# Moving the rounding of two quantised rows from VectorE to ScalarE in a pipelined tail

## What was changed

The scaling and the rounding of z leave VectorE for two ScalarE instructions, placed after the fourth GELU and ahead of the SiLU table load. The second rounding step of the inner row leaves VectorE for ScalarE, in two halves behind the third and the fourth SiLU. The constant gets a second column with the negative value, and VectorE's counts and waits follow. The limit to 127 is no longer applied in the second steps.

```diff
@@ -305,7 +305,7 @@
     ibT = sb("ibT", [P, F // P, P], BF16)
     bz = [sb(f"bz{u}", [P, D // BLOCK], F32) for u in range(4)]
     bi = [sb(f"bi{u}", [P, F // BLOCK], F32) for u in range(4)]
-    magic = sb("magic", [P, 1], F32)
+    magic = sb("magic", [P, 2], F32)
     warm = sb("warm", [P, 3], F32)
     xcol = sb("xcol", [P, C, P], F32)
     assert place[0] <= aux and aux + C * F * 2 + F * 4 <= 229368, (place[0], aux)
@@ -530,7 +530,7 @@
     HH = F // 2
     HT = HH // P
     ALLX = 4 * (NOUT + 4)
-    CA, CB, CC = 4, 3, 3
+    CA, CB, CC = 3, 3, 3
 
     def passes(engine, body):
 
@@ -592,7 +592,8 @@
 
     def tail_dve(v):
         v.wait_ge(s_x, ALLX)
-        v.memset(magic[:, :], MAGIC).then_inc(s_mg, 1)
+        v.memset(magic[:, 1:2], -MAGIC)
+        v.memset(magic[:, 0:1], MAGIC).then_inc(s_mg, 1)
 
         def body(t, slot, stages):
             a, i, c, d, e = t + 1, t, t - 1, t - 2, t - 3
@@ -611,13 +612,11 @@
             def quantise_z():
 
                 v.wait_ge(s_t1, a + 1)
+                at_least(v, s_qz, a - 1)
                 own_a(v.tensor_reduce(sa[:, 0:1], bz_t[:, :], AX.X, ALU.max, apply_absolute_value=True))
                 own_a(v.tensor_scalar(sa[:, 1:2], sa[:, 0:1], 1e-5, 1.0 / 127.0, ALU.max, ALU.mult))
                 v.tensor_scalar(sa[:, 4:5], sa[:, 1:2], wmean[:, 0:1], None, ALU.mult)
                 own_a(v.reciprocal(sa[:, 2:3], sa[:, 1:2]))
-                own_a(v.tensor_scalar(tq[:, :], bz_t[:, :], sa[:, 2:3], MAGIC, ALU.mult, ALU.add))
-                at_least(v, s_t3, a)
-                v.tensor_scalar(qz[:, :], tq[:, :], MAGIC, 127.0, ALU.subtract, ALU.min).then_inc(s_qz, 1)
 
             def gelu_max(k):
                 v.wait_ge(s_ge, HC * i + k + 1)
@@ -628,6 +627,8 @@
             if "B" in stages:
                 for k in range(HC):
                     v.wait_ge(s_hp, HC * i + k + 1)
+                    if k == 0:
+                        at_least(v, s_qh, 2 * i)
                     hk = hh[:, k * D:(k + 1) * D]
                     v.scalar_tensor_tensor(hk, bh[k % 2][:, :], sb2[:, 4:5], b1b[:, k * D:(k + 1) * D], ALU.mult, ALU.add).then_inc(s_hv, 1)
                     if k:
@@ -666,11 +667,6 @@
                     v.wait_ge(s_mzi, c + 1)
                     alone(v, s_passed["dve"])
                     v.tensor_scalar(mz8[:, :], mzi[:, :], 7.5 / 64, -7.5 / 64, ALU.min, ALU.max, saturate=False).then_inc(s_mz8, 1)
-                if "B" in stages and k < 2:
-                    part = slice(k * HH, (k + 1) * HH)
-                    v.wait_ge(s_ht, 2 * i + k + 1)
-                    at_least(v, s_t4, 2 * i)
-                    v.tensor_scalar(qh[:, part], hh[:, part], MAGIC, 127.0, ALU.subtract, ALU.min).then_inc(s_qh, 1)
                 if "D" in stages and k % 2:
                     part, blocks = slice(k // 2 * HH, (k // 2 + 1) * HH), slice(k // 2 * NI // 2, (k // 2 + 1) * NI // 2)
                     v.wait_ge(s_gv, HC * d + k + 1)
@@ -745,6 +741,12 @@
                     u = k // 2
                     act.wait_ge(s_t8, 2 * e + u + 1)
                     act.activation(ibT[:, u * HT:(u + 1) * HT, :].rearrange("p c t -> p (c t)"), bf(bq), ACT.Copy).then_inc(s_e8, 1)
+            if "A" in stages:
+                act.wait_ge(s_ca, CA * a + 3)
+                act.activation(tq[:, :], bz_t[:, :], ACT.Identity, bias=magic[:, 0:1], scale=stA[1 - slot][:, 2:3]).then_inc(s_mg, 1)
+                act.wait_ge(s_mg, a + 2)
+                at_least(act, s_t3, a)
+                act.activation(qz[:, :], tq[:, :], ACT.Identity, bias=magic[:, 1:2]).then_inc(s_qz, 1)
             if "D" in stages:
                 act.activation(warm[:, 1:2], magic[:, 0:1], ACT.Silu)
             for k in range(HC):
@@ -756,6 +758,11 @@
                     part = slice(k * HH, (k + 1) * HH)
                     act.wait_ge(s_hs, i + 1)
                     act.activation(hh[:, part], hh[:, part], ACT.Identity, bias=magic[:, 0:1], scale=stB[:, 12:13]).then_inc(s_ht, 1)
+                if "B" in stages and k >= 2:
+                    part = slice((k - 2) * HH, (k - 1) * HH)
+                    act.wait_ge(s_ht, 2 * i + k - 1)
+                    at_least(act, s_t4, 2 * i)
+                    act.activation(qh[:, part], hh[:, part], ACT.Identity, bias=magic[:, 1:2]).then_inc(s_qh, 1)
             if "A" in stages:
                 act.wait_ge(s_t3, a + 1)
                 act.activation(qzT[:, :, :].rearrange("p c t -> p (c t)"), bf(bq)[:, 0:D], ACT.Copy).then_inc(s_e3, 1)
```

## What the kernel has to compute

```python
def act_quant(x):                      # layer 2, by row
    scale = 127.0 / jnp.clip(jnp.max(jnp.abs(x), axis=-1, keepdims=True), 1e-5, None)
    return jnp.clip(jnp.round(x * scale), -128.0, 127.0) / scale
...
h = jax.nn.gelu(bitlinear(z, w1, b1), approximate=False)   # 512 -> 2048, z from the condition layer
x = x + bitlinear(h, w2, b2)                               # 2048 -> 512; both inputs act_quant, weights ternary
...
gate = mx_linear(z3, w_gate)                               # layer 3, blocks of 32 in small floats
up = mx_linear(z3, w_up)
inter = jax.nn.silu(gate) * up
x = x + mx_linear(inter, w_down)
```

## Where the time went without the edit

| What | Value |
|---|---|
| Median of 3 runs | 2299.79 us (2296.23 to 2306.43) |
| The profiled execution's own time | 2305.84 us |
| Span of the profile | 2304.1 us |
| PE busy | 1805.0 us (78%) |
| DVE busy | 1703.4 us (74%) |
| ACT busy | 1108.6 us (48%) |
| POOL busy | 623.3 us (27%) |
| Stretch 2000 to 2200 us, steady passes: PE, DVE, ACT, POOL busy | 159.20, 165.20, 127.71, 54.72 us |

### Profiler output for the unedited kernel

The page is one execution under the profiler, slowest core; times in us unless marked ns, Lnnn a source line. Parts: engine busy times, 40 slices in busy tenths (PEclk is TensorE's granted clock), DMA queues, the critical chain, the costliest instruction groups (busy, mean ns, idle before and its releaser), DMA issues.

```text
span 2304.1 us, 26631 instructions
## 1 busy us (share of the span) xinstructions
PE 1805.0 (78%) x7588; PEld 1179.1 (51%) x7588; DVE 1703.4 (74%) x2863; ACT 1108.6 (48%) x1730; POOL 623.3 (27%) x447
## 2 busy tenths in 40 slices
PE   2121999977999999996879898988876388777775
PEld 2111887764444444445767777766654233333332
DVE  7898796886889999994645476767664487888874
ACT  7787212112777777773321234343113466666652
POOL 0211221573444444444311000000000132222222
PEclk6555999988999999998989999999987799999997
DMA  5633221125998777828010131221425200000000
GB/s 171 230 124 104 82 66 46 15 36 141 264 263 240 181 192 190 245 56 283 30 34 1 51 98 58 84 86 54 121 65 127 70 19 28 27 27 27 19 10 14
DMA packets 211964, 229.10 MB, mean 99 GB/s; under 512 B 64351, under 2 KB 139758, under 8 KB 211712
## 3 DMA queue, kind: packets, MB, share of 16 engines
q1 hardware_dynamic: 191824, 193.89, 27.3%
q0 software_dynamic: 20016, 33.73, 7.5%
HBM read 250.82 MB, written 73.73 MB: 141 GB/s over the span
## 4 chain that ended last, share of the span: by engine, by line
PE 35%; DVE 28%; DMA 11%; issue 11%; ACT 10%; SPq 2%; POOL 2%; ACTq 0%; DVEq 0%; POOLq 0%
PE bank L2203 10%; PE bank L2094 5%; PE bank L2218 4%; PE bank L2108 2%; DMA zg<-zrow,slot_token 2%; DMA wt<-in_L_ffn_w_dram 2%; PE bank L887 2%; PE bank L865 2%; PE bank L2199 1%; PE bank L812 1%; PE bank L853 1%; DVE XT L1296 1%; DVE nf L1176 1%; DVE wv L1315 1%; PE bank L2130 1%
## 5 line engine op out<-in xcount | busy, mean ns | idle before, releaser
L2203 PE MATMUL bank<-ring_all,zTs 128*128 x640 | 291.3, 598 | 5.4 <-issue 5.1
L1998 POOL DMA_INDIRECT acc<-oe,slot_token x80 | 136.7, 1709 | 236.9 <-ACT oe L1778 229.2
L2203 PEld LDWEIGHTS bank<-ring_all,zTs 128*128 128x128 f32 x640 | 115.9, 191 | 125.9 <-issue 125.9
L2218 PE MATMUL bank<-ring_all,hTs 128*128 x320 | 151.0, 594 | 1.1 <-DVE hTs L1479 1.0
L2276 PE MATMUL bank<-W0h,Zh 128*128 128x512 f32 x256 | 106.7, 417 | 22.5 <-DVE cwb L1564 11.6
L2276 PE MATMUL bank<-W1h,Zh 128*128 128x512 f32 x256 | 104.5, 408 | 20.6 <-DVE cwb L1564 11.5
L2051 PE MATMUL bank<-ident,sg 128*128 128x128 f32 x64 | 17.7, 432 | 118.4 <-DVE sg L1255 118.4
L2276 PE MATMUL bank<-W0h,Zl 128*128 128x512 f32 x256 | 104.8, 409 | 0.0
L2276 PE MATMUL bank<-W0l,Zh 128*128 128x512 f32 x256 | 104.2, 407 | 0.0
L2276 PE MATMUL bank<-W1l,Zh 128*128 128x512 f32 x256 | 102.6, 401 | 0.0
L2276 PE MATMUL bank<-W1h,Zl 128*128 128x512 f32 x256 | 102.5, 400 | 0.0
(11 more groups left out here) (404 smaller groups left out, 5247.9 us busy)
## 6 DMA issues: line engine op xcount, KB each, us to landing
ring_all<-in_L_ffn_we_dram SPq DMA_DIRECT2D x240, 512.0 KB
wt<-in_L_ffn_w_dram SPq DMA_DIRECT2D x64, 256.0 KB
ratios<-ro SPq DMA_DIRECT2D x48, 256.0 KB, 2.4
acc<-zero SPq DMA_DIRECT2D x2, 4096.0 KB, 18.6
back<-acc SPq DMA_DIRECT2D x32, 256.0 KB
r<-ratios SPq DMA_DIRECT2D x32, 256.0 KB, 3.1
raw<-in_L_ffn_ws_dram SPq DMA_DIRECT2D x24, 256.0 KB, 3.4
ek<-fek SPq DMA_DIRECT2D x18, 256.0 KB, 3.3
```

Source lines behind the costliest of these rows:

```text
L1998: g.indirect_dma_start(out=accs[t % 2], out_offset=bass.IndirectOffsetOnAxis(ap=slot_token[:, t:t + 1], axis=0), in_=oe[t % 3][:, :], in_o ...
L2203: mm = pe.matmul(hbk[1][t % 2][:, :], zTs[t % 2][:, c, :], weights(c), start=(c == 0), stop=(c == C - 1))
L2218: mm = pe.matmul(obk[1 + t % 2][:, :], hTs[t % 2][:, m, :], weights(C + m), start=(m == 0), stop=(m == 1))
```

## Measured

Faster: a run takes 1.2% less time than it did.

The changed kernel takes 2273.27 us (2271.63 to 2278.29, 4 runs) against 2302.61 us of the kernel before (4 runs): ratio 0.9879, 95% interval 0.9849 to 0.9909, that is 29.3 us less. The profiled execution took 2278.29 us, its span is 2276.6 us.

A forecast was written before the change was run, and what follows sets the result against it. VectorE was taken as the tail's fullest engine, busy 165.2 of 200 us. A gain of 2.0 us a pass with the clock kept (28 us over 14 passes), weighed somewhat above 6 us otherwise, gave 2278 us, range 2264 to 2298.

The forecast's parts named there:

- the wait ahead of the third up group: TensorE's 2.25 us wait for VectorE's product before the third up-projection matmuls; it should shrink by 1.1 us.
- The sum: Forecast gain per steady pass: 2.0 us with the clock kept (28 us over 14), 0.4 us (6 us) otherwise.
- clock term: In TensorE's matmuls: if the clock no longer drops, two groups each regain about 0.8 us a pass.
- steady term: In each steady pass of the tail: 0.4 us gained, 6 us over 14 passes, if the clock still drops.
- The second half of the row: On ScalarE, behind the last SiLU and ahead of the copies releasing the closing matmuls: takes about 0.7 us back.
- net nothing: At the last GELU: it starts 1.2 us earlier, ScalarE then spends 1.2 us on z before the SiLU table.
- The way to the other side: ScalarE ends the middle: 1.23 us a pass lost, 17 us, about 2317 us; slower by over 0.5% had chance 0.08.

## Afterwards

### Why the prediction was right in the total and wrong in its parts

**The main cause.** The second rounding step of the inner row left VectorE, where it stood ahead of the products that TensorE waits for. With that step moved alone the kernel takes 2270.48 us against 2300.13; with the rounding of z moved alone it takes 2305.66 us against the same, no gain. The gain has two terms. Each pass of the pipeline is shorter by about a microsecond even where TensorE's clock is steady (28.67 us before, 27.70 after). And TensorE no longer drops to its lower clock, a fall below, behind a wait of 2.3 us for VectorE ahead of the third of the pass's four groups of up-projection matmuls. Over the 14 passes that hold both layers the traces differ by 22.6 us: 10.1 of them are falls of the clock (passes with falls exceeded the steady ones by 11.3 us before and by 1.2 after), the other 12.5 the shorter passes. Unread matmuls put into TensorE's two long waits of the old kernel, with no work moved, kept the clock in every pass once the pipeline was full and gave 2291.05 us against 2300.74, 9.7 us: that is the clock's term measured by itself.

In passes without a fall, from the matmuls of the second bit-linear product that close a pass to those of the next, the two parts of the change add up:

| | z on VectorE | z on ScalarE |
|---|---|---|
| inner row's second step on VectorE | 28.67 us | 29.05 us |
| inner row's second step on ScalarE | 27.31 us | 27.70 us |

The row is worth 1.35 us a pass, z costs 0.39. The part on z did not pay here: moved alone, the row gave as much as both.

**The total.** Forecast were 2278 us, between 2264 and 2298; measured were 2273.27. The direction and the place were right: the wait ahead of the third up group went from 2.25 to 1.14 us, the 1.1 us that were forecast.

**The step that failed: one pass taken for all.** The sum gave every pass 2.0 us with the clock kept, of which about 1.6 were the clock, and 0.4 us otherwise; both terms were mis-sized. The clock was read from one pass, which happened to hold a fall, as the longer times of two groups of matmuls; its 29.6 us were taken for a steady pass, which lasts 28.67. (The 1.03 us set against the slow third group are the second group's; the third takes 1.04 at the full clock.) Counted over the trace, 8 of 14 passes had a fall behind that wait, and 2 of them a second one behind another wait, which costs about 1.5 us. The fall behind the first wait makes a pass only 1.0 us longer: from the third to the fourth up group it took 3.34 us in place of 2.33, and the 2.33 already hold a wait of 0.42 us for VectorE. The falls that went were thus worth 10.1 us over the 14 passes, 0.7 a pass and not 1.6. The pass that was read did become 1.97 us shorter (29.67 to 27.70), but a pass without a fall saves 0.97, not 0.4.

That the total held is in part luck. The 14 passes gave 22.6 us, not the 28 of the sum; a clock term too large made up for a steady term too small, and 4.3 us more came from the passes that fill and empty the pipeline, for which the sum had no term.

**The second half of the row was mis-sized.** The second half of the inner row's step was to take 0.7 us back, since it stands on ScalarE ahead of the copies that release the closing matmuls. From the fourth up group to the closing matmuls a steady pass went from 3.85 to 4.12 us: 0.27 back. And the same half, gone from VectorE, brought the fourth up group nearer to the third, from 2.33 to 1.89 us, 0.44 that the sum did not have. With 1.19 us between the second and the third group (4.22 to 3.03) that makes the 1.35 us of the row within rounding.

**z was not net nothing.** Forecast was that the earlier start of the last GELU and ScalarE's 1.2 us on z cancel. The GELU came forward by 1.03 us. From its start to the SiLU table load behind it a pass of before took 0.65 us (2072.45 to 2073.10), and with z between them it took 2.07 (2002.20 to 2004.27), 1.42 more. The load of before:

```profile
2073.10 1.28 ACT L749 ACT_TABLE_LOAD   x1
```

So the load comes 0.39 us later, and the second up group starts 2.54 us after the first instead of 2.15. The estimate had halved the duration of a 1024-wide instruction (1.23 us to 0.6); the 512-wide ones took 0.76 and 0.72, as much of an instruction does not shrink with its width: the second step takes 1.14 us on 1024 elements and 0.72, not 0.57, on 512. The Trainium skill, "ScalarE: Activation LUTs", section "What ACT_TABLE_LOAD costs", gives a fixed part, 0.833 ns per element and about 93 ns for each operand that is a column with one value per partition; by it the two steps on z would take 0.80 and 0.71 us, an estimate from that page. The trace agrees within 0.04 us: 0.76 and 0.72.

**The way to the other side did not come.** ScalarE was to end the middle and bring the kernel to 2317 us. It is busier, 156 of 200 us in place of 128, but the second half of the row, which was to cost 1.23 us on the path, costs 0.27 there.

**What stays open.** The 4.3 us gained in the passes that fill and empty the pipeline were not traced to a cause, nor was why the clock falls behind a given wait in one pass and not in the next. The falls of each kernel were counted in one profiled execution.

### What to carry to other kernels

Before a pass of a loop is priced from its timeline, count over all passes how often it looks like that: here a fall of the clock that showed in the pass read was in 8 of 14. Work moved off the fullest engine paid here where TensorE waited for what stood behind it: the 1.9 us of row rounding did. The 1.2 us of z, whose wait looked just as long, did not, as ScalarE, which had waited, spent more on z than it had gained. And price a narrower instruction from the nearest one of its own width, not as a fraction of a wider one.

### What was not expected of the hardware

TensorE's clock fell behind waits of only 1.95 to 2.40 us between dense groups of matmuls, and not every time. Behind the same wait of the kernel before, the third up group took 1.04 us in one pass and 1.84 in the next, and the gate group after it 1.03 and 1.91. The granted clock reads 1.00 over a gate group of the one pass and 0.50 over the slow one of the other: these are the two levels, 2.4 and 1.2 GHz. The Trainium skill, "TensorE: Matmul & The Clock Gate", section "What's actually happening", has two levels and none between, half of the full one being the lower. The trace agrees: from a gate group's start to the next group's it takes 0.86 us at the one and 1.70 at the other, and from the start of an up group of 1.22 us, between the two ends, to the next group's the clock averages 0.86, which fits a change of level inside it.

Falls also turned up elsewhere. With the wait ahead of the third up group filled with unread matmuls, none came behind it, but 5 of 14 passes had one behind the other long wait, for ScalarE's copy of the inner tile of layer 3, where 2 had one before. Only with both waits filled did the granted clock read 1.00 from 2000 to 2200 us and the time go down with no work moved. In the changed kernel that other wait is still 1.87 to 2.11 us in every pass behind the first, yet a fall came in one of 14.
